# ACT casts the hidden products of unit m+2 instead of m+1 at the head of slot m, and POOL's low part moves with it

**Profiler page.** One profiled execution on the slowest core, in us unless ns is written; L12 is line 12 of the kernel. 1 busy time (PEld: TensorE's weight loads), 2 busy tenths in 40 slices (PEclk: granted clock), 3 DMA queues, 4 the chain that ended last, 5 costly groups with the idle time before them and its releaser, 6 DMA issues.

```text
span 454.3 us, 5221 instructions
## 1 busy us (share of the span) xinstructions
PE 400.5 (88%) x1936; PEld 187.1 (41%) x1936; DVE 341.6 (75%) x518; ACT 183.5 (40%) x309; POOL 135.1 (30%) x128
## 2 busy tenths in 40 slices
PE   1025979698699999999999999999999999999995
PEld 1012523343244444444444444444444444444442
DVE  5995789689797779889757879799657765555553
ACT  5314663374153653263233562533334222222221
POOL 3601032223133233333233332333322333333223
PEclk9999999899899999999999999999999999999999
DMA  7801452222330001000000001000000010000001
GB/s 258 265 1 35 131 173 78 71 69 69 121 124 2 0 1 47 0 2 0 1 0 1 0 1 48 1 1 0 1 0 1 0 48 1 0 2 0 1 0 46
DMA packets 11449, 18.19 MB, mean 40 GB/s; under 512 B 1184, under 2 KB 7328, under 8 KB 11424
## 3 DMA queue, kind: packets, MB, share of 16 engines
q1 hardware_dynamic: 11136, 17.83, 12.2%
q10 hardware_dynamic: 288, 0.04, 0.0%
HBM read 15.77 MB, written 2.10 MB: 39 GB/s over the span
## 4 chain that ended last, share of the span: by engine, by line
PE 75%; DVE 18%; ACT 3%; issue 2%; DMA 1%; POOL 0%; DVEq 0%; ACTq 0%
PE ps_gu L692 49%; PE ps_acc L704 23%; DVE G L454 3%; DVE G L444 3%; DVE G L449 2%; DVE hidden L519 2%; DVE w_lo L506 2%; DVE G L458 1%; DVE hidden L512 1%; PE ps_b L650 1%; DVE st L406 1%; DMA x_nat<-in_x 1%; PE ps_a L638 1%; DVE xT L463 1%; DVE F L437 1%
## 5 line engine op out<-in xcount | busy, mean ns | idle before, releaser
L373 POOL TENSOR_TENSOR h_lo<-hidden,h_hi 128x512 f16<-128x512 f32 x96 | 113.2, 1180 | 255.2 <-ACT h_hi L302 255.2
L692 PE MATMUL ps_gu<-xn_hi,w_hi 128*128 128x512 f16 x384 | 147.9, 385 | 5.7 <-DVE hidden L512 5.7
L692 PE MATMUL ps_gu<-xn_hi,w_lo 128*128 128x512 f16 x384 | 148.0, 385 | 0.0
L692 PE MATMUL ps_gu<-xn_lo,w_hi 128*128 128x512 f16 x384 | 148.0, 385 | 0.0
L295 ACT ACTIVATE hidden<-ps_gu 128x512 f32<-128x512 f32 x96 | 57.3, 597 | 212.9 <-PE ps_gu L692 212.8
L512 DVE TENSOR_TENSOR hidden<-hidden,ps_gu 128x512 f32<-128x512 f32 x96 | 65.9, 687 | 91.4 <-ACT hidden L295 90.6
L519 DVE TENSOR_TENSOR hidden<-hidden,comb 128x512 f32<-128x512 f32 x96 | 127.9, 1334 | 0.0
L704 PE MATMUL ps_acc<-h_hi,w_hi 128*128 128x512 f16 x192 | 73.0, 380 | 1.3 <-POOL h_lo L373 1.3
L704 PE MATMUL ps_acc<-h_lo,w_hi 128*128 128x512 f16 x192 | 73.0, 380 | 0.0
L704 PE MATMUL ps_acc<-h_hi,w_lo 128*128 128x512 f16 x192 | 72.8, 379 | 0.0
L302 ACT CAST h_hi<-hidden 128x512 f16<-128x512 f32 x96 | 58.6, 611 | 13.5 <-DVE hidden L519 13.5
(11 more groups left out here) (93 smaller groups left out, 233.5 us busy)
## 6 DMA issues: line engine op xcount, KB each, us to landing
w_stage<-in_weights SPq DMA_DIRECT2D x24, 384.0 KB, 3.1
x_nat<-in_x SPq DMA_DIRECT2D x8, 256.0 KB, 4.7
ctxT<-in_ctx SPq DMA_DIRECT2D x8, 256.0 KB, 5.2
xT<-in_xt SPq DMA_DIRECT2D x8, 256.0 KB, 5.4
out_y<-xT SPq DMA_DIRECT2D x8, 256.0 KB, 2.1
gate_w<-in_gate ACTq DMA_DIRECT2D x1, 32.0 KB, 2.8
par<-in_params ACTq DMA_DIRECT2D x1, 4.0 KB, 2.4
```

The lines of the kernel that those rows point to most:

```text
L373: nc.gpsimd.tensor_tensor(h_lo[:, n % SRING, :], hidden[:, n % HRING, :], h_hi[:, n % SRING, :], ALU.subtract).then_inc(hl_ready, 1)
L692: last = nc.tensor.matmul(ps_gu[:, n % 2, gu, :], w[:, j, col], xx[:, kh, tok], start=(kh == 0 and i == 0), stop=(kh == KH - 1 and i == 2))
```

**Starting point.**

- time, median of 3 runs: 456.94 us (456.02 to 457.6)
- profiled execution: its own time, span: 456.1 us, 454.3 us
- PE busy: 400.5 us (88%)
- DVE (VectorE) busy: 341.6 us (75%)
- ACT (ScalarE) busy: 183.5 us (40%)
- POOL (GpSimd) busy: 135.1 us (30%)
- granted TensorE clock, mean: 0.989
- multiply by comb, L519, x96: mean 1334 ns
- cast, L302, x96: mean 611 ns, idle before it 13.5 us in all, for L519
- low part, L373, x96: mean 1180 ns

**Task.**

```python
x = x + tanh(g_xattn) * wkv(layernorm(x), ctx)        # RWKV recurrence over 128 tokens, per channel
x = x + tanh(g_ffn) * moe(layernorm(x))
# moe: 32 experts, top 8, weights c_e normalised after a threshold
for each expert e:
    g, u = split(x @ w_gu[e].T)                       # 96 + 96 columns
    acc += ((silu(g) * u) @ w_d[e].T) * c_e
```

**Modification.** At the head of slot m, ACT casts unit m+2 where it cast m+1, and POOL subtracts for m+2 where it did for m+1. The waits inside both functions are written for the unit they are given, and nothing else moves.

```diff
@@ ACT
             for m in range(-LEAD, NU):
-                if 0 <= m + 1 < NU:
-                    act_high(act, m + 1)
+                if 0 <= m + 2 < NU:
+                    act_high(act, m + 2)
                 if 4 <= m + 9 < NJ:
                     weight_high(act, m + 9)
@@ POOL
             for m in range(-LEAD, NU):
-                if 0 <= m + 1 < NU:
-                    pool_low(pool, m + 1)
+                if 0 <= m + 2 < NU:
+                    pool_low(pool, m + 2)
                 if (p := stats_at(m)) is not None:
```

**Effect.** The edit cost 2.2% of the run time.

467.24 us (median of 5, 464.44 to 468.33) against 456.02 us (455.3 to 457.6) in runs on the same chip: a ratio of 1.0222, interval 1.0199 to 1.0246. The change is slower by 2.2%, and past the upper end of the forecast. The profiled execution of the changed kernel took 464.44 us, with a span of 462.6 us and a mean granted clock of 0.993.

What follows compares the result with a forecast made beforehand. TensorE was taken to set the pace, about 3.9 us a slot, except where VectorE carries RWKV work; 3 us for four later pairs plus 1.1 and 0.5 for the first group, about +4.5 less slack, gave 461.0 us, range 456.6 to 465.0.

Steps and rivals of the forecast that it cites:

- TensorE sets the pace and meets the residual add of the fifth pair with almost no slack: Behind start-up TensorE paces at about 3.9 us a slot; fifth pair's add starts 189.23, lasts 0.69, TensorE's transpose starts 190.06.
- In ordinary slots the new dependency fits: Where ACT has nothing else, 0.69 + 0.68 + 0.6 for the cast and 0.6 for the silu stay under 3.9 us.
- In a slot with an exp about 1.4 us is added to a chain that ACT sets: Behind two table loads and the exp, prod and multiply add about 1.4 us; product 170.41 moves to about 171.8.
- L519 drops to 0.68 us and gives back 0.97: VectorE's multiply, no longer beside POOL's low part, takes 0.68 us, not 1.65, leaving a net delay of about 0.5 us.
- POOL's hold moves to what follows; the scan grows: Behind L519, the 1.23 us scan may grow by up to 0.9 us, mixes by some tenths; residual add 1 to 2 later.
- The sum: 3 us for the four later pairs, 1.6 us for the two of the first group: Four pairs after the first group cost about 0.8 us each; the first group's two, bound by VectorE, 1.1 and 0.5.
- The other side: the shorter L519 frees VectorE, 455.0 us: VectorE gains 0.97 us in lagging slots; first group's residual adds come 1 us earlier each; faster by over 0.3%: 0.10.

**Why the prediction was wrong.**

The main cause of the slowdown: in the nine later slots in which ACT has to load the exp table, the cast of m+2 stands in front of the load and has to wait for VectorE's multiply of m+2, which comes only after the silu and product of m+4. The load starts 2.59 us behind the silu instead of 1.12, and TensorE arrives at VectorE's RWKV and routing work, which hangs on the exp, before it is done. With the exp put ahead of the cast in those nine slots the changed kernel took 455.44 us, 0.9976 of the time before. With only that wait added to the kernel before it took 474.06 us. With the wait in all other slots alone it took 457.04 us, no change. POOL's hold, which moves with the change, adds to it: with POOL's subtraction cut to 16 of 512 columns in both kernels the change costs 5.7 us instead of 10 to 11.

Point by point:

- *TensorE sets the pace and meets the residual add of the fifth pair with almost no slack.* Right: the add became 0.84 us longer and TensorE waited 0.60 for it.
- *In ordinary slots the new dependency fits.* Right: waiting in all slots without an exp cost nothing on balance, ratio 0.9992, though ACT's idle time before the cast grew from 13.5 to 169.9 us over the change.
- *In a slot with an exp about 1.4 us is added to a chain that ACT sets.* Right: 1.47 us in the routing slot, 1.46 in that of the fifth pair.
- *L519 drops to 0.68 us and gives back 0.97.* L519 did fall to 0.684 on average, and behind the exp of the fifth pair it gave the 0.97 back; a product of the values in the next slot took 0.77 of it again, beside POOL. But in a routing slot the chain runs through the exp and not through L519, so nothing came back there, and in the slot behind it 0.53 us did.
- *POOL's hold moves to what follows; the scan grows.* The hold moved, but to other operations: in the fifth pair both scans kept 1.23 us, while c, a product of the values and the residual add grew by 0.8 us each. It matters little where the exp is on time: the kernel with the exp first has the same 1.53 us for c and for the residual add, and took 455.44 us. By the Trainium skill, "SBUF — State Buffer", section "Who interferes with whom", a VectorE instruction with two SBUF inputs contends with a GpSimd one that reads SBUF, and the port pair that they share is an exclusive lock. The trace agrees: L519, two SBUF inputs, 1.65 us beside POOL and 0.68 alone; L512, one input in PSUM, 687 ns on average before and 686 after.
- *The sum: 3 us for the four later pairs, 1.6 us for the two of the first group.* Both sizes were off, and by luck they cancel: 4.6 us forecast, 4.7 measured. By the starts of TensorE's matmuls the fifth and the seventh pair cost 2.6 us each (1.1 at the evacuation, 0.8 at the residual add, 0.7 at the transposes of the normalised rows), of which only the residual add was foreseen, and the sixth and the eighth nothing. The first group cost nothing: the residual add of the third pair comes 0.5 us later, that of the fourth 0.4 earlier, and unit 17 starts at 125.45 us where it started at 125.98. TensorE's waits do grow there, by 2.2 us; but from 83 to 89 us its clock was 0.72 in the trace before and 1.00 after, and VectorE sets the pace behind that (TensorE waits 4.4 us before and 3.9 after for the fourth pair's residual add). The last down matmul of the kernel gave 1.0 back.
- **The step that failed is the list itself: "a slot with an exp" was priced for the pairs alone, and the three slots with the exp of the routing, which have the same two table loads, were left out.** They cost 1.6 us each, 4.8 in all, of which 4.1 are waits for c. With the exp put first in those three slots alone the median fell from 467.24 to 463.79 us, and the fastest run from 464.44 to 460.40. With that term the same sum gives 461.0 + 4.8 = 465.8 us.
- What is left between the traces and the medians is not settled. The traces differ by 8.3 us of span, the medians by 11.2. The trace at hand is that of the fastest run of the changed kernel, at a mean granted clock of 0.993; its four slower runs had 0.984 to 0.989, and the kernel before mostly 0.989. A difference of 0.004 is 1.9 us of 465, as an estimate, so the clock may be the larger part; but two runs of the changed kernel at the same 0.985 took 466.8 and 468.33 us.
- *The other side: the shorter L519 frees VectorE, 455.0 us.* In the changed kernel it did not: VectorE's busy time fell by 46 us, and it only waited longer, 138.0 us for the silu instead of 90.6. With the exp put first in all nine slots the effect is there in part: TensorE's transposes behind the first group's two residual adds start at 82.30 and 118.27 us instead of 83.20 and 119.95. The later groups lose 1.5 us again, and the time was 455.44 against 457.0 us, hardly more than nothing (ratio 0.9976, interval 0.9953 to 0.9999).

**What to carry to other kernels.**

Before an operation with a new wait is put ahead of others on an in-order engine, list every slot in which something long stands behind it, here every table load, by all of the callers and not by the one under study; then find for each the first place where the bottleneck engine meets the result, and its slack. An average fit (3.9 us a slot) says nothing of those nine. If the early operation is wanted, put it behind the long one in those slots: here that took the loss away (455.44 us). Time saved on an engine that is not met late is no gain: 46 us of it here, and a slower kernel. And place a loss by the starts of the bottleneck engine's operations, not by its waits alone: the waits of the first group grew by 2.2 us and cost nothing, and those for c cost 1.6 us each where the view shows 1.4.

**What the runs showed of the hardware.**

- A fixed amount of interference changes price with its place. POOL's 1.16 us subtraction cost VectorE's multiply 0.97 us in most slots of the kernel before (median of L519 1648 ns, least 677), and removing nearly all of it in the kernel before saved 3% (442.84 us).
- ScalarE loaded a table in 1.28 us in all 20 loads of each trace, two for each exp between silus. By the Trainium skill, "ScalarE: Activation LUTs", section "What ACT_TABLE_LOAD costs", about 1283 ns; the trace agrees.
- The price of one delay hangs on where the other engine's hold lies. The wait ahead of the exp cost 17 us with POOL's subtraction left on L519 (474.06 against 457.0 us), 10 to 11 where the subtraction moves with it, and 5.7 where it is cut to 16 columns in both kernels.
